# A two-layer vision tower on one core: the first expert's rows from one-hot products instead of a scatter and a load

## The diff under test

It has four parts.

1. **One-hot rows.** `slots_dve` makes a matrix `hot` of 128 tokens x 160 places for each tile: 1 where the token's place in expert 0 is that column and the token chose expert 0. A new step "first" (`first_rows_pe`) multiplies each tile's rows (`xn` in layer 0, `xin` in layer 1) with it, two fp32 products of 160 columns for each tile, summed over the tiles in PSUM banks 1 and 2. The result is expert 0's rows, already transposed. `rows_in_pe` for expert 0 and its `load_rows` go, the scatters stay, and expert 1's rows still come from the table. The 160 place numbers are a further constant with a DMA of its own.
2. **Gates.** `counts_dve` is split from `gates_dve`, and `gates_dve` stands behind `moe_dve` in both layers.
3. **End of the first attention.** For the last tile: the norm of tile 2 is begun by VectorE ahead of the tile's second value product and ended by GpSimd (`refine`, `norm_apply`) ahead of its scatter of tile 2; "rT" of tile 2 moves behind the last value product; "out" of tile 3 is cut in two, the first half ahead of the last `oT`; "place" of tile 2, which also gives its slots, moves behind "out" and "ln" of tile 3; the routing results of tiles 2 and 3 get banks 3 and 5, so the last "out" waits for `wo_taken` only.
4. **Exp in PSUM.** ScalarE's exp writes over the scores in PSUM instead of into `ex`, and the multiply L537 reads PSUM and the mask; a score product now waits for that multiply (`prob_ready`) instead of for exp, and exp waits for nothing new.

```diff
 C_ROW0, C_IOTA, C_HEAD, C_ROUND = 5 * P, 5 * P + E, 5 * P + 2 * E, 5 * P + 3 * E
-C_ALL = C_ROUND + 1
+C_SLOT = C_ROUND + 1
+C_ALL = C_SLOT + CAP
...
+        hot = sb("hot", [P, NT, CAP])
...
-        ROUTE_BANK = ((0, 0, 0, 0), (7, 7, 7, 0))
...
             st.step(nc.vector.tensor_tensor(rowf[:, t, :], PLACE[layer][t], const[:, C_ROW0:C_ROW0 + E], ALU.add))
+            nc.vector.scalar_tensor_tensor(hot[:, t, :], const[:, C_SLOT:], rowf[:, t, 0:1],
+                                           sel[:, t, 0:1].to_broadcast([P, CAP]), ALU.is_equal,
+                                           ALU.mult).then_inc(hot_ready, 1)
             st.step(nc.vector.tensor_tensor(prod[:, :, t, :], oh[:, :, t, :],
...
 
-        def gates_dve(dve, st, layer):
-
+        def counts_dve(st, layer):
             st.step(nc.vector.tensor_reduce(mostf[:], COUNT[layer], AX.X, ALU.max))
             nc.vector.tensor_copy(most[:, layer:layer + 1], mostf[:]).then_inc(cnt_ready[layer], 1)
+
+        def gates_dve(dve, st, layer):
...
                     yield "q", *nxt
+                last = t == NT - 1
                 if t and half == 0:
-                    yield "out", t - 1, 0
+                    yield "out", t - 1, 1
                 yield "value", t, 2 * half
-                if t and half == 1:
+                if t and half == 1 and not last:
                     yield "rT", t - 1, 0
                 if nxt:
                     yield "k", *nxt
+                if last and half == 0:
+                    yield "ln", t - 1, 0
                 yield "value", t, 2 * half + 1
-                if t and half == 0:
+                if t and half == 0 and not last:
                     yield "ln", t - 1, 0
                 if half == 0 and t + 1 < NT:
                     yield "xT", t + 1, 0
-                if t and half == 1:
+                if t and half == 1 and not last:
                     yield "logit", t - 1, 0
                 if nxt:
                     yield "score", nxt[0], 2 * nxt[1]
                     yield "score", nxt[0], 2 * nxt[1] + 1
                     yield "v", *nxt
-                if t and half == 1:
+                if t and half == 1 and not last:
                     yield "place", t - 1, 0
+                if last and half == 1:
+                    yield "rT", t - 1, 0
+                    yield "out", t, 0
                 yield "oT", t, half
-            for step in "out", "ln", "rT", "logit", "place":
+            yield "logit", NT - 2, 0
+            yield "out", NT - 1, 1
+            yield "ln", NT - 1, 0
+            yield "place", NT - 2, 0
+            for t in range(NT - 2):
+                yield "first", t, 0
+            for step in "rT", "logit":
                 yield step, NT - 1, 0
+            yield "first", NT - 2, 0
+            yield "place", NT - 1, 0
+            yield "first", NT - 1, 0
...
                     pe.wait_ge(fill_taken, FILL["k", t, g // 2] + 1)
                     if n >= 2:
-                        pe.wait_ge(exp_ready, n - 1)
+                        pe.wait_ge(prob_ready, n - 1)
...
                         pe.wait_ge(T_taken[0], 2)
+                    elif t < NT - 1:
+                        pe.wait_ge(slot_ready[0], t)
                     else:
-                        pe.wait_ge(slot_ready[0], t)
-                    for c in range(KF):
+                        pe.wait_ge(wo_taken[0], t)
...
-                    mm.then_inc(wo_full[0], 1)
+                    if g == 1:
+                        mm.then_inc(wo_full[0], 1)
...
                     if t + 2 < NT:
                         pe.wait_ge(T_taken[0], t + 3)
-                    transpose_pe(pe, 1, t)
...
                     places_pe(pe, 0, t)
+                elif step == "first":
+                    if t == 0:
+                        pe.wait_ge(fill_taken, len(fills))
+                    first_rows_pe(pe, 0, t)
...
                     act.wait_ge(tanh_done, n + 1)
-                    if n >= 2:
-                        act.wait_ge(prob_ready, n - 1)
-                    nc.scalar.activation(ex[:, g % 2, :, :].rearrange("p (b a) n -> p b (a n)", b=2), sc, ACT.Exp,
-                                         scale=CLAMP).then_inc(exp_ready, 1)
+                    nc.scalar.activation(sc, sc, ACT.Exp, scale=CLAMP).then_inc(exp_ready, 1)
...
-                    nc.vector.tensor_tensor(pr[:, g % 2, :, :], ex[:, g % 2, :, :], causal,
+                    b = 3 + 2 * (g % 2)
+                    nc.vector.tensor_tensor(pr[:, g % 2, :, :].rearrange("p (b a) n -> p b a n", b=2),
+                                            ps[:, b:b + 2, 0:2 * P].rearrange("p b (a n) -> p b a n", a=2), causal,
                                             ALU.mult).then_inc(prob_ready, 1)
...
                     nc.vector.tensor_tensor(h[:, t, :], h[:, t, :], ps[:, 0, 0:D], ALU.add).then_inc(wo_taken[0], 1)
                 elif step == "ln":
                     dve.wait_ge(wo_taken[0], t + 1)
-                    norm_tile(dve, st, t, h, xn, ln_done[1])
+                    if t == NT - 2:
+                        norm_stats(dve, st, t, h, outer_guess)
+                    else:
+                        norm_tile(dve, st, t, h, xn, ln_done[1])
...
+        def first_rows_pe(pe, layer, t):
+
+            pe.wait_ge(hot_ready, layer * NT + t + 1)
+            if layer == 1:
+                pe.wait_ge(xin_ready, t + 1)
+            src = (xn, xin)[layer]
+            for k in range(KD):
+                mm = nc.tensor.matmul(ps[:, FIRST_BANK + k, 0:CAP], src[:, t, k * P:(k + 1) * P], hot[:, t, :],
+                                      start=(t == 0), stop=(t == NT - 1))
+            if t == NT - 1:
+                mm.then_inc(main[layer].xT_full, 1)
...
-        def split_rows_in_dve(dve, m, n, s, w):
+        next_rows = ps[:, 0, 0:KD * CAP].rearrange("p (k n) -> p k n", k=KD)
+        first_rows = ps[:, FIRST_BANK:FIRST_BANK + KD, 0:CAP]
+
+        def split_rows_in_dve(dve, m, n, s, w, both=next_rows):
             dve.wait_ge(m.xT_full, n + 1)
-            both = ps[:, 0, 0:KD * CAP]
...
 
             pe.wait_ge(cnt_ready[L], 1)
-            pe.wait_ge(m.x_load[0], 32)
-            rows_in_pe(pe, m, 0)
             with pe.Fori(0, E // 2 - 1) as it:
...
-            split_rows_in_dve(dve, m, 0, 0, wslot[:, 0, :])
+            split_rows_in_dve(dve, m, 0, 0, wslot[:, 0, :], first_rows)
...
             sp.wait_ge(scattered, 16 * 2 * NT * (L + 1))
-            for s in range(2):
-                load_rows(sp, m, s, s)
+            load_rows(sp, m, 1, 1)
...
             yield "inner", last
+            yield "first", 0
+            yield "first", 1
             yield "rT", last
             yield "logit", last
             yield "place", last - 1
+            yield "first", 2
             yield "place", last
             yield "xin", last
+            yield "counts", 0
+            yield "first", last
...
+            sp.dma_start(const[:, 0:C_SLOT], const_d[:, 0:C_SLOT]).then_inc(const_ld, 16)
...
+            sp.dma_start(const[:, C_SLOT:], const_d[:, C_SLOT:]).then_inc(small_ld, 16)
...
+            own = Steps(pool, pool_step)
             for t in range(NT):
+                if t == NT - 2:
+                    pool.wait_ge(outer_guess, 1)
+                    refine(nc.gpsimd, newton[:, 1, :], own.step, t, own.step)
+                    norm_apply(nc.gpsimd, t, h, xn, ln_done[1])
                 scatter(pool, 0, t, xn)
...
             attn0_dve(dve, st)
+            counts_dve(st, 0)
+            moe_dve(dve, 0)
             gates_dve(dve, st, 0)
-            moe_dve(dve, 0)
             norm2_dve(dve, st)
             attn1_dve(dve, st)
+            moe_dve(dve, 1)
             gates_dve(dve, st, 1)
-            moe_dve(dve, 1)
```

More of the change, by code:

```diff
@@ L93, in constants @@
     c[:, C_ROUND] = ROUND
+    c[:, C_SLOT:] = np.arange(CAP)
     return c
@@ L483, in attn0_pe @@
                         pe.wait_ge(T_taken[0], 2)
-                    else:
-                        pe.wait_ge(slot_ready[0], t)
-                    for c in range(KF):
+                    elif t < NT - 1:
+                        pe.wait_ge(slot_ready[0], t)
+                    else:
+                        pe.wait_ge(wo_taken[0], t)
+                    halves = range(2) if t < NT - 1 else (g,)
+                    for c in (4 * b + a for b in halves for a in range(4)):
                         if c % 4 == 0:
@@ L545, in attn0_dve @@
                                             ALU.mult).then_inc(o_taken, 1)
-                elif step == "out":
+                elif step == "out" and g == 1:
                     dve.wait_ge(wo_full[0], t + 1)
@@ L593, in __init__ @@
                 self.xT_full, self.xT_ready = sem(f"{name}_xT_full"), sem(f"{name}_xT_ready")
-                self.gu_full, self.g_ready, self.hid_ready = (
-                    sem(f"{name}_gu_full"), sem(f"{name}_g_ready"), sem(f"{name}_hid_ready"))
```

(17 more changed lines are left out.)

20 lines of the change are left out of this document (11 added, 9 removed).

## What the kernel has to compute

```python
h = embed(x, L0_tok_weight)                       # 512 tokens x 256
h = h + attn0(layernorm(h))                       # 16 heads of 64, softclamped, causal, softmax; 16 tokens an image
h = h + moe0(layernorm(h))                        # top 2 of 8 experts
h = h + attn1(layernorm(h))                       # 16 heads of 16, random sin/cos features
h = h + moe1(layernorm(h))                        # top 2 of 8, own norm per expert, gelu

def moe0(x):
    w, sel = top_k(x @ gate, 2); w = softmax(w)
    for e in range(8):
        y = (silu(x @ w1[e]) * (x @ w3[e])) @ w2[e]     # 256 -> 1024 -> 256
        out += y * (weight of e for this token, 0 if not chosen)
```

## The kernel as it stood

| what | us |
|---|---|
| three runs | 444.26, 446.76, 445.55 (median 445.55) |
| the profiled execution | 446.09 |
| its span, first to last instruction | 444.2 |
| PE busy | 352.5 |
| VectorE busy | 236.6 |
| GpSimd busy | 195.9 |
| ScalarE busy | 172.1 |

### Profiler output for the unedited kernel

How to read it: one execution, slowest core, us unless ns; L and a number is a source line. 1 busy time by engine, 2 the same in 40 slices (tenths; PEclk the granted TensorE clock), 3 DMA queues, 4 the chain that set the end, 5 groups by cost and what they waited for, 6 DMA issues and landing times.

```text
span 444.2 us, 9449 instructions
## 1 busy us (share of the span) xinstructions
PE 352.5 (79%) x3380; PEld 304.7 (69%) x3380; DVE 236.6 (53%) x771; ACT 172.1 (39%) x405; POOL 195.9 (44%) x124
## 2 busy tenths in 40 slices
PE   5999899997619999999960897999951599999930
PEld 4877788885409999899950785788841477777820
DVE  1834852536224555455533607668875377667713
ACT  1155153433013443434330248776602144345400
POOL 0015601010170498889806290022586037778424
PEclk9999999998857999999985699999965599999985
DMA  8999300000010788878242500000001168868213
GB/s 284 417 428 421 162 1 25 1 25 1 25 53 18 298 314 313 310 283 294 82 196 78 207 1 0 2 1 1 25 24 46 32 208 262 282 225 244 110 41 118
DMA packets 16352, 65.08 MB, mean 147 GB/s; under 512 B 2880, under 2 KB 8512, under 8 KB 11584
## 3 DMA queue, kind: packets, MB, share of 16 engines
q1 hardware_dynamic: 14784, 60.46, 37.4%
q0 software_dynamic: 1536, 4.20, 3.0%
HBM read 54.94 MB, written 9.70 MB: 146 GB/s over the span
## 4 chain that ended last, share of the span: by engine, by line
PE 61%; DVE 10%; issue 9%; ACT 9%; DMA 5%; POOL 5%; SPq 0%; POOLq 0%; DVEq 0%; ACTq 0%
PE ps L709 11%; PE ps L711 9%; PE ps L710 9%; PE ps L436 6%; PE ps L469 3%; PE ps L1345 3%; PE ps L1142 2%; PE ps L1154 2%; PE ps L999 2%; PE ps L1130 2%; POOL area_y L567 2%; ACT ps L522 2%; DVE area_a L537 2%; PE ps L489 2%; PE ps L612 2%
## 5 line engine op out<-in xcount | busy, mean ns | idle before, releaser
L709 PE MATMUL ps<-xeT,wslot 128*128 128x160 bf16 x384 | 84.1, 240 | 7.0 <-DVE xeT L774 3.3
L710 PE MATMUL ps<-xeT,wslot 128*128 128x160 bf16 x384 | 83.6, 238 | 0.0
L892 POOL TENSOR_TENSOR area_q<-wslot 128x4096 bf16<-128x4096 f32 x8 | 56.1, 7019 | 37.4 <-DMA wslot<-blob_dram 37.4
L898 POOL TENSOR_TENSOR area_w<-wslot 128x2048 bf16<-128x2048 f32 x16 | 57.6, 3601 | 10.7 <-DMA wslot<-blob_dram 10.7
L711 PE MATMUL ps<-xeT,area_q 128*128 128x160 bf16 x256 | 55.0, 238 | 0.0
L709 PE MATMUL ps<-hid,wslot 128*128 128x160 bf16 x256 | 53.7, 233 | 0.0
L711 PE MATMUL ps<-hid,area_w 128*128 128x160 bf16 x256 | 53.6, 233 | 0.0
L710 PE MATMUL ps<-hid,wslot 128*128 128x160 bf16 x256 | 53.5, 233 | 0.0
L709 PEld LDWEIGHTS ps<-xeT,wslot 128*128 128x128 bf16 x384 | 38.6, 101 | 13.6 <-issue 5.8
L892 POOL TENSOR_TENSOR area_w<-wslot 128x2048 bf16<-128x2048 f32 x8 | 28.8, 3601 | 28.4 <-DMA wslot<-blob_dram 20.5
L786 DVE TENSOR_TENSOR hid<-ps,hid 128x160 bf16<-128x160 f32 x128 | 39.8, 316 | 1.0
(11 more groups left out here) (173 smaller groups left out, 813.0 us busy)
## 6 DMA issues: line engine op xcount, KB each, us to landing
wslot<-blob_dram SPq DMA_DIRECT2D x8, 2048.0 KB, 7.7
wslot<-blob_dram SPq DMA_DIRECT2D x16, 1024.0 KB, 5.5
wslot<-blob_dram SPq DMA_DIRECT2D x8, 1031.0 KB, 5.2
slots_dram<-hid SPq DMA_DIRECT2D x8, 544.0 KB, 13.5
xe<-slots_dram SPq DMA_DIRECT2D x16, 128.0 KB, 2.0
slots_dram<-ye SPq DMA_DIRECT2D x16, 128.0 KB, 4.9
area_x<-x_dram SPq DMA_DIRECT2D x4, 384.0 KB, 6.4
area_w<-wq_dram SPq DMA_DIRECT2D x1, 1024.0 KB, 9.3
```

The lines of the kernel that those rows point to most:

```text
L709: nc.tensor.matmul(out, w_high[:, s, high_at:high_at + P], x_high, start=first, stop=False)
L710: nc.tensor.matmul(out, w_high[:, s, high_at:high_at + P], x_low, start=False, stop=False)
L892: nc.gpsimd.tensor_tensor(w_low1[L][:, s, :], wslot[:, s, 0:SECOND[L]], w_high[:, s, 0:SECOND[L]], ALU.subtract).then_inc(main[L].low1_rea ...
L898: nc.gpsimd.tensor_tensor(w_low2[:, s, :], wslot[:, s, o:o + KF * D], w_high[:, s, o:o + KF * D], ALU.subtract).then_inc(main[L].low2_read ...
```

## Timing with the edit

Faster: a run takes 3.5% less time than it did.

The changed kernel takes 429.92 us, the median of 4 executions (429.56 to 432.41). The kernel before took 446.15 beside it on the same chip (444.26 to 448.16, 4 executions). The ratio is 0.965, with a 95% interval of 0.959 to 0.971. Forecast was 427.2, faster; the gain is 16.2 us where 18.4 was forecast. The profiled execution took 429.79 (span 428.0).

What follows compares the result with a forecast made beforehand. PE held 61% of the chain of waits, with gains where the chain leaves PE: -2.0 - 2.5 - 6.9 - 7.0 = -18.4 us, giving 427.2 us against the median of 445.55; range 420.5 to 433.

Steps and rivals of the forecast that it cites:

- Exp in PSUM, -2.0: First attention's mask multiplies: one SBUF input no longer stalls beside GpSimd, PE's 1.88 us wait goes; -2.0 us, bounds 0 and -2.0.
- End of the first attention, -2.5: Layer 0, tile 3's norm comes earlier through the new order of steps; -2.5 us, bounds -4.4 and -1.0.
- I expect the same dip: Clock dip at tile 3's "out" in layer 0, 2 us before, expected again; "out" taken to end at 114.2.
- the clock comes up earlier: Rival: busier PE ends half clock at both experts' starts (-2.3, -1.4) and out's dip (-1.9); 421.6 to 425, chance 0.22.
- Hand-over of layer 0, 6.1 us: Tile 3's norm to expert 0 in layer 0: 6.1 us instead of 13.03, -6.9 us, bounds -7.1 and -5.0.
- The bound of 1.08: Tile 3's four one-hot products in layer 0's hand-over: 0.54 us at full clock to 1.08 at half, 0.8 taken.
- The bound of 2 us for the loop's entry: Layer 0's hand-over: loop entry on PE and VectorE, covered by idle before, might cost up to 2 us.
- Hand-over of layer 1: Layer 1: expert 0 begins at 343.6 in place of 350.64; -7.0 us, bounds -8.3 and -6.0.
- Matrices beside GpSimd: One-hot matrices on VectorE beside GpSimd's SBUF reads: could lose up to 1.1 us each by the skill page; nothing counted.
- Gates, loads, constants: 0: Both layers: gates moved behind the experts, one load less and one small DMA more per layer; nothing counted.
- no new wait at the seam: Rival: loop entry, GpSimd's late norm of tile 2 or expert 1's rows take back 3 to 6 us; 430 to 433, chance 0.10.
- the experts did not stay at half clock: Rival, slower: PE stays at 1.2 GHz into the experts; 452 us if for three experts of layer 0, chance 0.03.

Runs made afterwards that it cites:

- E10: The kernel before, unchanged, measured and profiled once more: 446.16 us, ratio 0.999.
- E1: Changed kernel with exp written to the SBUF buffer again, so the mask multiply reads two SBUF inputs: 431.23 us, ratio 0.963 to the kernel before.
- E9: The kernel before with the exp in PSUM as the only change: 446.31 us, ratio 0.999.
- E5: Changed kernel with GpSimd computing each of layer 0's two opening weight differences twice, exp still in PSUM: 430.82 us, ratio 0.967 to the kernel before.
- E2: Changed kernel with the gates made ahead of the experts again in both layers: 430.23 us, ratio 0.961 to the kernel before.
- E8: Changed kernel with TensorE multiplying constants into an unused bank where it waits in both hand-overs: 424.12 us, ratio 0.951 to the kernel before.
- E3: Changed kernel with the one-hot rows undone in layer 1 alone, expert 0's rows scattered and loaded: 437.55 us, ratio 0.979 to the kernel before.
- E6: Changed kernel with GpSimd computing the two opening weight differences twice and exp in SBUF again: 439.73 us, ratio 0.989 to the kernel before.
- E7: Changed kernel with layer 1's place product of tile 3 ahead of tile 2's one-hot products: 429.50 us, ratio 0.963 to the kernel before.
- E11: Changed kernel with the one-hot rows undone in both layers, other parts kept: 442.49 us, ratio 0.993 to the kernel before.

## Afterwards

### Why the prediction was right

The mechanism and its place were right for the two hand-overs, three quarters of the sum: expert 0 no longer waits for slots, scatter and load, and they gave 12.9 us of the 13.9 forecast. The first expert matmul was forecast near 122 and 332 and came at 121.52 and 332.69; tile 3's norm near 115.9 and came at 114.92. That the total is so close is in part luck: one term of the sum is not there in the medians, another was larger than forecast, and a cost that was not in the sum took 1.7 back.

- *Exp in PSUM, -2.0.* Right for the profiled pair (-2.13), wrong as a gain of the kernel. The step that failed is "So I take the stall as gone" carried over to the median: PE's wait of 1.88 us was one execution's, E10 and E1 lack it, and E9 against E10 measures nothing (0.999 each, give or take 0.4%). In after the two multiplies ran at full speed beside GpSimd's first operation, but ended at 44.91, ahead of the second at 45.67, so that profile doesn't test the second meeting; E5 does. One profile showed 2 us that the runs don't have.
- *End of the first attention, -2.5.* Measured -4.3, the bound of -4.4. The sum itself was good at either clock. Counted from the start of tile 2's "out", it had the end of tile 3's "out" at 112.3 at full clock and at 114.2 with a dip; after, which had no dip, gives 112.4 and E2, which had one, 114.05. "I expect the same dip" came true in six of the ten profiles with the new order and not in the one of the result. There the rival "the clock comes up earlier" got its -1.9 for out's dip, by chance of the execution; its other two parts did not come.
- *Hand-over of layer 0, 6.1 us.* Measured 6.60, for -6.4 instead of -6.9. The matrix took 0.39 (taken: 0.35). The 0.8 us for the last one-hot products is where the rest lies: the four ran at half clock and took 1.43. The bound of 1.08 was four spacings of 0.27; in the trace the last starts 0.96 behind the first and itself takes 0.47. In E8, at full clock, they took 0.81 and the hand-over 5.97. It is 7.0 to 7.3 in E1, E2, E3, E5 and E6, where the clock was at half nearly from its start. The bound of 2 us for the loop's entry misread its row: the 2.11 us ahead of L709 in the earlier trace rows are VectorE's scale, shift and split of the rows (348.65 to 350.51), and L757 has the same 2.11 in after.
- *Hand-over of layer 1.* Forecast 7.0 less, measured 6.5 less, for the same reason: the last one-hot products took 1.41. What was read from the order, place of tile 3 behind "first" of tile 2, is there, and E7 prices it at 1.4 us.
- *Matrices beside GpSimd.* All eight took 0.385 to 0.390 us; nothing lost, as taken. They stood beside no work of GpSimd, its one-column steps or a scatter; one was still running as a 1.3 us apply began (315.77), none began inside one, so the price of 1.1 us was not put to the test here. PE's product at 52.89 has no gap ahead of it, and no multiply took over 0.7.
- *Gates, loads, constants: 0.* E2 confirms the gates. Expert 1's rows held PE for no more than 0.3 us.
- *What was not in the sum: the last store.* It cost 1.7 us of the gain between the two profiles. The expectation of E10, that 1.59 us was an odd reading, fell. The last store's issue on SP in before, then in after:

```profile
426.89 0.43 SPq L935 DMA_DIRECT2D slots_dram<-ye  x1
```
```profile
408.97 2.13 SPq L983 DMA_DIRECT2D slots_dram<-ye  x1
```

All four profiles with the load in layer 0 (before, E9, E10, E11) have 1.59 or 1.60 us from issue to landing; the ten without it, E3 with the load in layer 1 among them, have 2.4 to 3.3. E3 and E11 differ only in layer 0's flag. In nine of those ten SP's issue itself takes 1.2 to 2.1 us, where the median store's takes 0.35; in E5 it takes 0.43 and the store lands after 2.71 all the same, so the issue alone isn't it. What makes the store slow is open; no run was made on it.

The other rivals fell: no new wait at the seam, the experts did not stay at half clock, and the first products waited for no load. With the medians the account is: one-hot rows 12.6 with the slower store in it (forecast 13.9), new end of the first attention 3 to 4 (2.5), exp in PSUM nothing that can be told from 0 (2.0).

### What to carry to other kernels

A stall that needs two engines to meet within tenths of a microsecond is a coin toss: look for it in a second profile before it is counted, or force the meeting, as E6 did. Where a scatter to memory and a load back stand between two stages on the same core, a product with a one-hot matrix on the chip replaces both; here it took 0.39 us of VectorE and 0.8 to 1.4 of TensorE for each tile, mostly under other waits, and gave 6.4 to 6.5 us for each layer. And where PE waits in short gaps ahead of dense work, what it does in them sets the speed behind them: constants multiplied into a free bank were worth another 5.4 us in E8.

### What was not expected of the hardware

- Matmuls of 512 columns that do nothing, 21 and 46 (the text on E8 says 22 and 49), kept the granted clock at 1.00 from tile 3's norm on in both hand-overs, and 68 more through the 16 us between the layers. In after it was 0.50 from 117.0 to 127.3 us, from 222.8 to 239.9 and from 315.0 to 335.5.
- The clock's fall at the end of the first attention differs between executions of one kernel: in the kernel before the window from 106 to 109 us has 0.84 in one profile and 0.50 in the other, and "out" takes 5.53 and 6.24 us. The embedding's 48 products, the first work of the kernel, took between 12.1 and 13.6 us in 14 profiles. Differences under 1.5 us of two profiled executions say nothing without the row that they come from.
- The last store lands after 1.6 us or after 2.4 to 3.3, by whether the first layer has one load more, nearly 300 us earlier. The rows show that the two go together in 14 profiles, not why.
